# Where the shared slots get their transposed h: from tiles that stage one has stored

## What was changed

Stage one now stores its transposed tile `hturn`, which gets a second buffer, in a new tensor `ht_dram` (`store_ht`, 256 KB a tile). The shared slots load that tile straight into `ht` (`load_ht`) and wait for the load (`s_htd`); they need neither `hin` nor `transpose_rows` nor ScalarE's copy. The routed slots gather rows and transpose them as before, and the first three gathers no longer wait for transposes. TensorE's first gate product waits until the last weight chunk has been split (`s_wfree`, QN). The rows of `h_dram` are still stored, for the gathers. The constant `iota_j` moves into memory that is free only later, and GpSimd writes it after the last router product.

```diff
@@ -64,10 +64,12 @@
     x_rows = x.rearrange("b (t p) d -> (b t) p d", p=P)
     out_rows = out.rearrange("b (t p) d -> (b t) p d", p=P)
     h_dram = nc.dram_tensor("h_dram", [TOKENS, 2 * D], F16).ap()
+    ht_dram = nc.dram_tensor("ht_dram", [TOKENS, 2 * D], F16).ap()
     y_dram = nc.dram_tensor("y_dram", [ET * P, D], F32).ap()
     part_dram = nc.dram_tensor("part_dram", [S1T * P, D], F32).ap()
     meta_dram = nc.dram_tensor("meta_dram", [SLOTS, 4], F32).ap()
     h_tiles = h_dram.rearrange("(t p) d -> t p d", p=P)
+    ht_tiles = ht_dram.rearrange("(t p) d -> t p d", p=P)
     y_tiles = y_dram.rearrange("(t p) d -> t p d", p=P)
     part_tiles = part_dram.rearrange("(t p) d -> t p d", p=P)
     ds = bass.ds
...
@@ -99,7 +100,7 @@
         wr = sb("wr", [P, KD, 2, E], F16, actx)
         lmask = sb("lmask", [P, B], F32, actx)
         xt = sb("xt", [P, 2, 2, KD, P], F16, actx)
-        hturn = sb("hturn", [P, 2, KD, P], F16, actx)
+        hturn = sb("hturn", [P, 2, 2, KD, P], F16, actx)
         xam = sb("xam", [P, P], F32, actx)
         xinv = sb("xinv", [P, T], F32, actx)
         small = sb("small", [P, 16], F32, actx)
...
@@ -206,6 +208,7 @@
 
         s_bnd, s_bndr, s_hcon = sems("s_bnd", "s_bndr", "s_hcon")
         s_ch, s_hhi, s_hlo, s_hst = *sems("s_ch", "s_hhi", "s_hlo"), sems("s_hst0", "s_hst1")
+        s_hts = sems("s_hts0", "s_hts1")
         s_th, s_ht = sems("s_th", "s_ht")
 
         s_rt = sem("s_rt")
...
@@ -394,6 +405,12 @@
                 dst = h_tiles[t] if i is None else h_tiles[ds(t, 1)].rearrange("a p d -> (a p) d")
                 sp.dma_start(dst, h16[:, c % 2, :, :].rearrange("p a d -> p (a d)")).then_inc(s_hst[c % 2], 16)
 
+            def store_ht(c, i):
+                t = tval(c, i)
+                sp.wait_ge(s_ht, tval(c, i, 1))
+                dst = ht_tiles[t] if i is None else ht_tiles[ds(t, 1)].rearrange("a p d -> (a p) d")
+                sp.dma_start(dst, hturn[:, c % 2, :, :, :].rearrange("p a k n -> p (a k n)")).then_inc(s_hts[c % 2], 16)
+
             def step(c, i=None):
                 if 0 <= c - 1 < QN - 1:
                     load_w(c - 1, i)
@@ -401,6 +418,8 @@
                     load_x(c + 4, i)
                 if 0 <= c - 1 < T:
                     store_h(c - 1, i)
+                if 0 <= c - 3 < T:
+                    store_ht(c - 3, i)
 
             for c in range(-2, 6):
                 step(c)
@@ -413,11 +432,12 @@
 
 
 
-            def load_h(s):
-                if s.c >= 2 * 2 or not s.first:
-                    sp.wait_ge(s_fth, s.h - 1)
-                src = h_tiles[s.tile] if isinstance(s.tile, int) else h_tiles[ds(s.tile, 1)].rearrange("a p d -> (a p) d")
-                sp.dma_start(hin[:, s.hpar, :, :].rearrange("p a d -> p (a d)"), src).then_inc(s_hin[s.hpar], 16)
+            def load_ht(s):
+
+                if s.hc >= 2:
+                    sp.wait_ge(s_gu, s.n + 1 - (s.c - last_slot(s.hc - 2)))
+                src = ht_tiles[s.tile] if isinstance(s.tile, int) else ht_tiles[ds(s.tile, 1)].rearrange("a p d -> (a p) d")
+                sp.dma_start(ht[s.hpar].rearrange("p a k n -> p (a k n)"), src).then_inc(s_htd[s.hpar], 16)
 
             def load_acc(s):
 
@@ -442,22 +462,25 @@
                 sp.dma_start(dst, yout[:, s.par, :]).then_inc(s_yst[s.par], 16)
 
 
+            for t in range(T - 2, T):
+                store_ht(t, None)
             sp.wait_ge(s_wfree, QN - 1)
             for b in range(2):
-                sp.wait_ge(s_hst[b], 16 * (T // 2))
-            for t in range(2):
-                load_h(Slot(2 * t))
+                sp.wait_ge(s_hts[b], 16 * (T // 2))
+            load_ht(Slot(0))
             sp.wait_ge(s_rt, T)
             sp.wait_ge(s_ch, 1)
             for t in range(2):
                 load_acc(Slot(2 * t))
 
-            load_h(Slot(4))
+            sp.wait_ge(s_wfree, QN)
+            load_ht(Slot(2))
+            load_ht(Slot(4))
             store_part(Slot(1))
             load_acc(Slot(4))
             with sp.Fori(0, (S1T - 3) // 2) as i:
                 for t in range(1, 3):
-                    load_h(Slot(2 * t + 4, i))
+                    load_ht(Slot(2 * t + 4, i))
                     store_part(Slot(2 * t + 1, i))
                     load_acc(Slot(2 * t + 4, i))
             for t in range(S1T - 2, S1T):
...
@@ -546,6 +567,9 @@
                                pattern=[[1, P]], channel_multiplier=-1).then_inc(s_const, 1)
             pool.iota(pay[:, :, :, 0].bitcast(I32), [[P, T], [0, 2]], base=0, channel_multiplier=1).then_inc(s_const, 1)
             pool.memset(pay[:, :, :, 3], 0.0).then_inc(s_const, 1)
+            pool.wait_ge(s_rt, T)
+            pool.iota(iota_j[:, :], [[1, ET]], base=0, channel_multiplier=0,
+                      allow_small_or_imprecise_dtypes=True).then_inc(s_const, 1)
 
             pool.wait_ge(s_meta0, 16)
             pool.wait_ge(s_const, 10)
@@ -565,7 +589,9 @@
 
             def gather_h(s):
 
-                pool.wait_ge(s_fth, s.h - 1)
+                if s.c >= N1 + 2:
+                    pool.wait_ge(s_fth, s.j - 1)
+                    pool.nop(nofuse=True)
                 col = meta[:, s.j, 0:1] if isinstance(s.j, int) else \
                     meta[:, ds(s.j, 1), 0:1].rearrange("p a c -> p (a c)")
                 pool.tensor_copy(idx[:, s.hpar:s.hpar + 1], col.bitcast(I32)).then_inc(s_ix, 1)
@@ -576,9 +602,10 @@
                     in_offset=bass.IndirectOffsetOnAxis(ap=idx[:, s.hpar:s.hpar + 1], axis=0)
                 ).then_inc(s_hgat[s.hpar], 16)
 
-            gather_h(Slot(N1))
-            with pool.Fori(0, (ET - 1) // 2) as i:
-                for c in range(N1 + 1, N1 + 3):
+            for c in range(N1, N1 + 3):
+                gather_h(Slot(c))
+            with pool.Fori(0, (ET - 3) // 2) as i:
+                for c in range(N1 + 3, N1 + 5):
                     gather_h(Slot(c, i))
 
 
@@ -693,10 +720,10 @@
                 dst, src = w_views(c, i, HI)
                 nc.scalar.activation(dst, src, ACT.Copy, scale=small[:, 8 + c % 2:9 + c % 2]).then_inc(s_whi, 1)
 
-            def copy_ht(h, hpar):
-
-                a.wait_ge(s_fth, h + 1)
-                nc.scalar.activation(ht[hpar], p_fth, ACT.Copy).then_inc(s_fht, 1)
+            def turn_rows(s):
+
+                a.wait_ge(s_fth, s.j + 1)
+                nc.scalar.activation(ht[s.hpar], p_fth, ACT.Copy).then_inc(s_fht, 1)
 
             def copy_xt(c, i):
 
@@ -720,9 +747,11 @@
             def copy_hturn(c, i):
 
                 a.wait_ge(s_th, tval(c, i, 1))
-                if c >= 1:
-                    a.wait_ge(s_rt, tval(c, i))
-                nc.scalar.activation(hturn[:, :, :, :], p_th, ACT.Copy).then_inc(s_ht, 1)
+                if c >= 2:
+                    a.wait_ge(s_rt, tval(c, i, -1))
+                    a.wait_ge(s_hts[c % 2], tval(c // 2, i, 0, 3) * 16)
+                    a.nop(nofuse=True)
+                nc.scalar.activation(hturn[:, c % 2, :, :, :], p_th, ACT.Copy).then_inc(s_ht, 1)
 
             def step(c, i=None):
                 if 0 <= c + 1 < T:
...
@@ -768,8 +795,8 @@
                     nc.scalar.activation(r_s, r_s, ACT.Exp).then_inc(s_re, 1)
 
             def slot(s, prev):
-                if s and s.last and s.c < NS - 1:
-                    copy_ht(s.h + 1, 1 - s.hpar)
+                if s and N1 <= s.c + 1 < N2:
+                    turn_rows(s.next_routed())
                 if prev:
                     a.wait_ge(s_ta, prev.n + 1)
                     nc.scalar.activation(at[:, prev.par, :, :, :], p_at, ACT.Copy).then_inc(s_at, 1)
...
@@ -1244,23 +1271,15 @@
                 if c == 3:
                     pe.wait_ge(s_m16, 1)
                     pe.wait_ge(s_const, 10)
-                    pe.wait_ge(s_fht, 3)
                     pe.matmul(p_rank, upper16, m16, start=True, stop=True)
                     pe.matmul(p_count, ones16, m16, start=True, stop=True).then_inc(s_rmm, 1)
                 if c == 4:
                     pe.wait_ge(s_rcp, 2)
 
-            def transpose_rows(hc, i):
-
-                hpar = hc % 2
-                if hc < H1:
-                    landed, count = s_hin, hc // 2 + 1
-                elif hc < H2:
-                    landed, count = s_hgat, (hc - H1) // 2 + 1
-                else:
-                    landed, count = s_hin, (H1 + 1 - hpar) // 2 + (hc - H2) // 2 + 1
-                pe.wait_ge(landed[hpar], tval(count, i, 0, 1) * 16)
-                transpose_halves(p_fth, hin[:, hpar, :, :]).then_inc(s_fth, 1)
+            def transpose_rows(s):
+
+                pe.wait_ge(s_hgat[s.hpar], tval((s.hc - H1) // 2 + 1, s.i, 0, 1) * 16)
+                transpose_halves(p_fth, hin[:, s.hpar, :, :]).then_inc(s_fth, 1)
 
             def weights(w, s, e, k, half):
                 if s.shared:
@@ -1275,7 +1294,12 @@
 
             def gate_up_high(s, e):
 
-                pe.wait_ge(s_fht, s.h + 1)
+                if s.shared:
```

(39 more changed lines are left out.)

## The program it belongs to

```python
# x: (16, 256, 512) float32, a conditioned layer and then a mixture of experts
H = einsum('btd,od->bto', x, W)
h = H + scalings[idx] * lora_B[idx] @ (lora_A[idx] @ x)      # low rank 16, 8 adapters
shared = silu(h @ Ws_gate) * (h @ Ws_up) @ Ws_down           # hidden 704
scores = softmax(h @ W_router)                               # 8 experts
top2 values, top2 indices = top_k(scores, 2)
routed = sum over the 2 experts of value * (silu(h @ We_gate[e]) * (h @ We_up[e])) @ We_down[e]   # hidden 352
out = x + routed + shared
```

## Where the time went without the edit

| | before |
|---|---|
| time, median of 3 | 1091.82 us |
| the profiled execution: its own time / its span | 1093.61 us / 1091.8 us |
| busy over the span: TensorE, VectorE, ScalarE, GpSimd | 1030.7, 566.0, 574.3, 350.3 us |
| 40 to 160 us (in stage one): TensorE, ScalarE, VectorE busy of 120 | 119.0, 118.4, 111.1 us |
| DMA share and GB/s, 80 to 120 us | 0.72, 240 |
| 190 to 203 us: TensorE busy of 13, granted clock | 4.86 us, 0.74 |
| 203 to 228 us: TensorE busy of 25, granted clock | 21.18 us, 0.79 |
| 228 to 350 us: TensorE busy of 122 | 110.53 us |
| 470 to 840 us (routed slots): TensorE busy of 370, clock | 370.00 us, 1.00 |
| 840 to 1000 us (late shared slots): TensorE busy of 160 | 157.31 us |
| waits of TensorE for VectorE's `low` (L1133), 840 to 1092 us | 5.9 us, 12 times |
| VectorE writes the last positions (L1072) | 248.20 to 248.37 us |
| ScalarE splits the last weight chunk (L694), VectorE follows (L860) | 205.54 to 207.11, 207.14 to 208.96 us |

### One profiled run, no edit

The page is one execution under the profiler, slowest core; times in us unless marked ns, Lnnn a source line. Parts: engine busy times, 40 slices in busy tenths (PEclk is TensorE's granted clock), DMA queues, the critical chain, the costliest instruction groups (busy, mean ns, idle before and its releaser), DMA issues. The chain is left out here.

```text
span 1091.8 us, 24770 instructions
## 1 busy us (share of the span) xinstructions
PE 1030.7 (94%) x7843; PEld 638.9 (59%) x7844; DVE 566.0 (52%) x1431; ACT 574.3 (53%) x779; POOL 350.3 (32%) x494
## 2 busy tenths in 40 slices
PE   4999999599996999999999999999999999999993
PEld 3666666355664666666666666666666655655551
DVE  5799997487543433333333333333335555556562
ACT  3799998544342555555555555555553333433331
POOL 1110010006773112111111211211107777776662
PEclk8999999799998999999999999999999999999997
DMA  4666775202323222322222222222234444544440
GB/s 136 198 224 233 227 237 178 95 30 69 68 71 63 68 77 77 94 79 77 88 85 77 86 87 77 77 94 79 77 102 145 159 144 148 181 142 144 153 135 29
DMA packets 66808, 125.83 MB, mean 115 GB/s; under 512 B 13928, under 2 KB 24312, under 8 KB 66776
## 3 DMA queue, kind: packets, MB, share of 16 engines
q1 hardware_dynamic: 50280, 78.29, 21.7%
q0 software_dynamic: 16496, 47.10, 14.7%
HBM read 86.81 MB, written 38.55 MB: 115 GB/s over the span
## 5 line engine op out<-in xcount | busy, mean ns | idle before, releaser
L1287 PE MATMUL ps<-wg,low 128*128 (+1 forms) x1080 | 326.5, 315 | 1.2 <-ACT low L699 1.2
L1287 PE MATMUL ps<-wu,low 128*128 (+1 forms) x1080 | 326.3, 315 | 0.0
L1333 PE MATMUL ps<-wd,at 128*128 (+3 forms) x1215 | 286.6, 381 | 0.9 <-ACT at L775 0.9
L1121 DVE SCALAR_TENSOR_TENSOR low<-ps,cu,low 128x352 f32<-128x352 f32 x135 | 78.7, 583 | 394.6 <-ACT low L782 394.5
L784 ACT ACTIVATE low<-low,fsm 128x352 f16<-128x352 f32 x135 | 79.4, 588 | 247.0 <-DVE fsm L819 247.0
L1333 PEld LDWEIGHTS ps<-wd,at 128*128 128x128 f16 (+1 forms) x1215 | 117.1, 98 | 132.1 <-issue 10.3
L775 ACT ACTIVATE at<-ps 128x768 f16<-128x768 f16 x135 | 109.4, 810 | 141.6 <-PE ps L1316 141.6
L1294 PE MATMUL ps<-wg,low 128*128 (+1 forms) x540 | 163.9, 314 | 0.0
L1294 PE MATMUL ps<-wu,low 128*128 (+1 forms) x540 | 163.8, 314 | 0.0
L1287 PEld LDWEIGHTS ps<-wg,low 128*128 128x128 f16 x1080 | 106.1, 98 | 55.0 <-ACT low L699 1.4
L1287 PEld LDWEIGHTS ps<-wu,low 128*128 128x128 f16 x1080 | 106.2, 98 | 53.4
(11 more groups left out here) (172 smaller groups left out, 1232.0 us busy)
## 6 DMA issues: line engine op xcount, KB each, us to landing
y_dram<-route SPq DMA_DIRECT2D x71, 256.0 KB, 2.0
wu<-in_x_dram SPq DMA_DIRECT2D x32, 256.0 KB, 4.4
h_dram<-h SPq DMA_DIRECT2D x32, 256.0 KB, 2.2
low<-h_dram SPq DMA_DIRECT2D x32, 256.0 KB, 3.6
acc<-in_x_dram SPq DMA_DIRECT2D x32, 256.0 KB, 3.6
stage<-in_L_ffn_We_gate_dram SPq DMA_DIRECT2D x8, 704.0 KB, 4.4
stage<-in_L_ffn_We_up_dram SPq DMA_DIRECT2D x8, 704.0 KB, 4.4
out_dram<-acc POOLq DMA_DIRECT2D x21, 256.0 KB
```

The lines of the kernel that those rows point to most:

```text
L1121: V.scalar_tensor_tensor(out=act[:, :], in0=p_u[s.par], scalar=col(cu, s.n), in1=act[:, :], op0=ALU.mult, op1=ALU.mult).then_inc(s_a, 1)
L1287: pe.matmul(dst[s.par], ht[s.hpar][:, HI, k, :], weights(w, s, e, k, wh), start=(k == 0 and wh == HI), stop=False)
L1333: mm = pe.matmul(p_y[prev.par], at[0:rows, prev.par, a_, k, :], weights(wd, prev, e, k, b_)[0:rows], start=(m == 0), stop=(m == len(parts) ...
```

## On the chip

Run time stayed within half a per cent, down by 0.46%.

| | before | after |
|---|---|---|
| time, median of 13 runs each | 1093.61 us | 1088.24 us (1085.67 to 1092.37) |
| ratio, 95% interval | | 0.9954 [0.9947, 0.9962], which is -5.0 us |
| the profiled execution: its own time / its span | 1093.61 / 1091.8 us | 1088.31 / 1086.2 us |
| busy: TensorE, VectorE, ScalarE, GpSimd | 1030.7, 566.0, 574.3, 350.3 us | 1017.6, 558.7, 544.1, 349.4 us |

The account below looks back on a forecast made before the run. The prediction took TensorE to set the pace in both shared stages. It summed +2.3 (turn), -0.9 (early), +0.5 (stores), -9.2 (late) and +2 (waits for VectorE) to -5.3 us, so 1086.5 us, range 1081 to 1093.

Parts of the forecast that it names:

- later start of stage two: Turn between the stages: store, then load of tile 0, puts first gate matmul near 209.4 us, first SiLU at 215.6: +2.3 us.
- late gain of 9.2 us: Late shared slots: 21 tiles without their eight transposes gain 0.44 us each on TensorE's stream, 9.2 us.
- 2 us turned into waits for VectorE: Late shared slots: some 2 us of the gain become TensorE waits for VectorE's split of the activation (12 before, 5.9 us).
- the stores in stage one, +0.5 us: Stage one: 32 added stores take DMA time that has room, while ScalarE and TensorE are full; +0.5 us allowed.
- early gain of 0.9 us ahead of the positions: Early shared slots: only about two groups of transposes dropped ahead of the routing positions count, -0.9 us.
- The rest of the early argument: Early slots behind the positions: TensorE's gain only lengthens its 9.50 us wait for the first gathered rows.
- strongest way to a slower kernel: Stage one: stores delay weight loads 0.3 us in each of 32 steps (+9.6), late slots lose half their gain: 1100 us.

## Afterwards

### Why the prediction held, and where its terms missed

The forecast was 1086.5 us, -5.3 us, as a sum of a later start of stage two, a small early gain, a small cost of the stores and the gain of the late slots. Measured were 1088.24 us against 1093.61, ratio 0.9954 [0.9947, 0.9962], -5.0 us. The sum is right within 0.3 us partly by luck, because misses cancel: the late slots gave 2.6 us more than the sum had for them, the early ones 1.1 us less, and 1.15 us in the routed slots and at the end had no term.

**The main cause.** The 21 late shared tiles gained 9.80 us (slot 91 to slot 134: 267.85 us before, 258.05 after), as TensorE's stream there has eight transposes fewer a tile. With the transposes alone put back into 20 of these tiles, and no copy by ScalarE, the stretch from slot 92 on went from 252.19 back to 261.90 us (261.54 before the change), and the kernel took 1098.61 us, ratio 1.0058 [1.0038, 1.0079]. So it is the stream, and neither ScalarE's dropped copy nor earlier loads.

**The late gain of 9.2 us, less 2 us turned into waits for VectorE.** The first part held (0.45 us a tile, steps of 6.31 us that became 5.86). Of the 2 us given back little or nothing came. What the 43 steps have beyond 5.86 us each and beyond the 21 groups of transposes is 6.4 us before and 6.1 us after. Most slots that lost their transposes became as short as the slots that never had them, so VectorE's split was in time there too. From 820 to 1080 us TensorE waited 5.9 us for it before (12 times) and 6.8 us after (6 times). One of these waits, 2.2 us before and 2.5 after, stands behind the last SiLU, so the 12 waits and 5.9 us that the forecast started from were 11 and 3.7 us within the slots, and after the change 5 and 4.3 us. The mis-sized term is these 2 us: it measured 0.6 by the waits and -0.3 by the steps.

**The later start of stage two, +2.3 us, and the stores in stage one, +0.5 us.** Together +2.83 us at the first SiLU, of which 0.68 us are there at the last copy of the transposed h and go with the stores. The path was as forecast: last copy, store, load, first gate product, 24 matmuls of which the first ones run at the lower of TensorE's two clock levels, 1.2 GHz (granted clock 0.50; they follow each other at 0.29 us until about 213.6, then at 0.15; TensorE had been idle 4.36 us). Two details missed in opposite directions. The load of tile 0 took 2.7 us until the first matmul and not the median of 3.6, so this came at 208.68 us (forecast 209.4) and the last one ended near 214.8 (215.2). But ScalarE's table load of 1.28 us was left out: it stands directly ahead of the SiLU and shares its wait, so it now comes behind the matmuls, where before it came behind the coefficients. The page "ScalarE: Activation LUTs" of the Trainium skill, section "What ACT_TABLE_LOAD costs", gives about 1283 ns for the load itself; the trace agrees with 1.28 us. With tile 0's load moved ahead of the last store, and the first product no longer held for the last weight chunk, the first SiLU started at 211.71 instead of 216.19 us and the kernel took 1083.80 us, ratio 0.9925 [0.9911, 0.9938]: about 3 us of the late gain had been paid at the turn. The two edits were made together, so which of them gave how much is open.

The steps of stage one didn't change with the stores: tile 28's copy of the transposed h starts at 188.57 us before and at 188.50 after. The cost is at the end, where a store is issued on the queue ahead of the last weight load (at 196.28 instead of 195.87 us) and ScalarE waits 4.08 instead of 3.34 us for that chunk. In the kernel with tile 0 loaded early, leaving the stores out (its shared slots load untransposed rows of the same size) shortened that wait from 4.05 to 3.29 us and brought the first SiLU from 211.71 to 210.82; its total, ratio 0.9909 [0.9892, 0.9926], is not clear of the one with the stores. Two other kernels with the stores waited 4.10 and 4.81 us there. So the size of this cost is known from single executions only, as 0.7 to 0.9 us.

**The early gain of 0.9 us ahead of the positions.** It did not come, and this step failed: the positions were written 2.84 us later than before, the whole delay of the turn. In slots 2 to 6 each SiLU lies 2.83 to 2.85 us behind its place before, though the transposes of slots 3 and 5 are gone; with those put back the delay over the same slots was as constant (2.43 to 2.45 us, from 2.42 at slot 0). TensorE doesn't set the pace there: in slots 3 and 5 it waited 0.78 and 1.82 us for VectorE's split of the activation instead of 0.33 and 1.36, so each dropped group of 0.45 us became a wait for VectorE. The trace shows what holds VectorE up: after slot 4's SiLU at 241.84 us it takes up that slot's product only at 245.07, as it works on the routing (`route`) without a gap until then. No run took that work away. The rest of the early argument held: slots 7 to 20 gained 2.67 us, and TensorE's wait for the first gathered rows grew from 9.50 to 11.77 us. The longer wait had a price that the forecast had not: behind it TensorE stayed at its lower clock level (1.2 GHz, granted clock 0.50) for 13 gate and up matmuls instead of 9, and the last early slot's SiLU came 6.79 us behind its first transpose there instead of 6.18. This took 0.6 us, and the gathered rows, which came 0.4 us sooner after slot 6, hid most of it. With ten groups of transposes put back there the wait was 9.54 us, the first gathered rows were taken up within 0.05 us of the same place, that SiLU came 6.12 us behind the first transpose, and the ratio was 0.9963 [0.9948, 0.9977].

**What the forecast had not.** The routed slots took 0.56 us more (444.71 instead of 444.15 us for 70 of them), the other kernels tried took 444.34 to 444.71, and no run explains it. From the last SiLU to the end it takes 24.28 instead of 23.69 us: VectorE's scale was held 1.16 us instead of 0.86, and from the start of the last down product to VectorE's addition behind it took 4.06 us instead of 3.76. The sum is then 2.83 (turn) + 0.22 (to the last early slot) + 0.56 (routed) - 9.80 (late) + 0.59 (end) = -5.6 us, the difference of the two spans.

**The strongest way to a slower kernel,** stores that slow every step of stage one through its weight loads, did not occur: from 0 to 203 us the DMA share rose from 0.63 to 0.73, and tile 28's copy of the transposed h still started where it did. Only the wait for the last chunk is seen to grow.

### What to carry to other kernels

Price work that is dropped from the pacing engine separately on each side of every wait that another chain sets: here 8 transposes were worth 0.45 us in each late tile and nothing in the early ones, whose gain went into waits for VectorE and then into the wait for the gathered rows. That longer wait kept TensorE at its lower clock for longer behind it and cost 0.6 us. When an operand now comes through memory, look at its first use: a load that waits for the last store, while its own data was stored long ago, delays the start of the stage, and in the timelines that delay ran through to the end. On the first use of a function, count its table load behind whatever its input waits for.

### What the runs showed of the hardware

A table load of ScalarE (1.28 us) moved from a place behind VectorE's coefficients to one behind TensorE's product, as if it shared the wait of the activation that follows: the timeline has it with "9.32 <-PE" in the changed kernel, with "4.96 <-DVE" before the change, and with "4.97 <-DVE" in the kernel that loaded tile 0 early, whose first product ended sooner. In all three the activation started 1.30 us behind the start of the load.

A long idle stretch of TensorE has a second price here: behind waits of 9.50 and 9.54 us for the first gathered rows, slot 21's SiLU came 6.18 and 6.12 us after TensorE had started again, and in the other four kernels, behind waits of 11.77 to 13.75 us, 6.50 to 7.00 us, as more of its matmuls ran at the lower of its two clock levels.

In the late slots small VectorE operations stretch while GpSimd adds. In the changed kernel's timeline an operation of 0.22 us took 1.27 and one of 0.16 took 1.22, each ending 0.03 us behind one of GpSimd's additions of 1.28 and 1.26 us; TensorE waited 1.09 us, and the step between the two SiLUs (988.85 to 995.98) was 7.13 instead of 5.86 us:

```profile
990.87 1.28 POOL L631 TENSOR_TENSOR route<-route 128x512 f32<-128x512 f32 x1
990.91 1.27 DVE L846 SCALAR_TENSOR_TENSOR fsm<-scale_c,fsm 128x1 int32<-128x1 f32 x1
...
992.31 1.26 POOL L634 TENSOR_TENSOR acc<-acc,route 128x512 f32<-128x512 f32 x1 [0.16 <-POOL route L631]
992.38 1.22 DVE L1158 TENSOR_TENSOR cy<-fsm,cd 128x1 f32 x1
...
994.14 0.51 PE L1340 MATMUL ps<-ident,low 128*128 128x128 f16 x6 [1.09 <-DVE low L1160]
```

The page "SBUF — State Buffer" of the Trainium skill, section "SBUF: two separate sides", says that VectorE with two inputs in SBUF and a GpSimd operation that reads SBUF lock each other out of a shared pair of ports for a whole instruction. These rows agree, as both stretched operations have two inputs in SBUF and end with GpSimd's. After the change the four late steps over 6.4 us hold 4.7 of the 6.1 us that the 43 steps have beyond 5.86 us each.
